# A third slot in the ring of raw products of a fused embedding and CIN tower

## What was changed

`RAW_RING` goes from 2 to 3. `prod` grows by one slot of 128 x 2 x 512 float32; a P slot's raw product goes to the place given by its number modulo three, and VectorE waits for the subtraction of three P slots before instead of two. The orders of all engines, the instructions and the rings of `p_hi` and `p_lo` stay as they are.

```diff
 N_RING = 4
-RAW_RING = 2
+RAW_RING = 3
 P_RING = 4
 D_RING = 4
```

## The computation

```python
e = stack([tbl_f[ids[:, f]] for f in range(39)], axis=1)        # (2048, 39, 16)
h = x = e
for i, S in enumerate([128, 128, 128]):
    Wr = Ws[i].reshape(39, h.shape[1], S)
    out = relu(einsum('bfd,bgd,fgs->bsd', x, h, Wr) + bs[i][None, :, None])
    if i != 2:
        h, direct = out[:, :64], out[:, 64:]
    else:
        direct = out
    outs.append(direct)
z = sum(concatenate(outs, axis=1), axis=-1)                     # (2048, 256)
h = maximum(concatenate([z, dense_ctx], axis=1) @ W_top1 + b_top1, 0)
h = maximum(h @ W_top2 + b_top2, 0)
y = h @ W_top3
```

## Baseline

| | |
|---|---|
| time, median of 3 runs | 2565.95 us (2564.54 to 2567.2) |
| profiled execution: its time, its span | 2567.86 us, 2566.0 us |
| granted TensorE clock, mean | 0.993 of full speed |
| TensorE busy | 2419.5 us (94%) |
| VectorE busy | 2273.7 us (89%) |
| GpSimd busy | 1972.5 us (77%) |
| ScalarE busy | 1782.4 us (69%) |
| chain that ended last | POOL 58%, issue 22%, DVE 9%, ACT 6%, PE 3% |
| one p_lo subtraction on GpSimd | 2389 ns, 576 of them |
| one gather on GpSimd | 958 ns, 624 of them |
| one product of two tiles on VectorE | 1214 ns, 1024 of them |

### One profiled run, no edit

How to read it: one execution, slowest core, us unless ns; L and a number is a source line. 1 busy time by engine, 2 the same in 40 slices (tenths; PEclk the granted TensorE clock), 3 DMA queues, 4 the chain that set the end, 5 groups by cost and what they waited for, 6 DMA issues and landing times.

```text
span 2566.0 us, 32448 instructions
## 1 busy us (share of the span) xinstructions
PE 2419.5 (94%) x8188; PEld 1517.4 (59%) x8188; DVE 2273.7 (89%) x2500; ACT 1782.4 (69%) x2445; POOL 1972.5 (77%) x1207
## 2 busy tenths in 40 slices
PE   0699999999999999999999999999999999999999
PEld 0355565666656566666656666565666556566666
DVE  1679999999989999999999998999999899999994
ACT  1567777777767776767777676777777677677764
POOL 6768788787878878787887878788787887856560
PEclk9799999999999999999999999999999999999999
DMA  2544444443444444444444444444444444453330
GB/s 63 140 110 124 120 128 114 116 137 113 124 117 117 122 117 125 116 119 133 117 121 117 126 117 113 136 112 121 126 116 123 115 121 120 115 138 110 99 92 11
DMA packets 194592, 296.36 MB, mean 115 GB/s; under 512 B 41315, under 2 KB 55907, under 8 KB 194382
## 3 DMA queue, kind: packets, MB, share of 16 engines
q1 hardware_dynamic: 174582, 290.81, 40.6%
q0 software_dynamic: 19968, 5.15, 2.2%
q10 hardware_dynamic: 8, 0.01, 0.0%
HBM read 285.98 MB, written 9.84 MB: 115 GB/s over the span
## 4 chain that ended last, share of the span: by engine, by line
POOL 58%; issue 22%; DVE 9%; ACT 6%; PE 3%; DMA 1%; POOLq 0%; SPq 0%; DVEq 0%; ACTq 0%
POOL p_lo L486 36%; POOL emb L475 21%; DVE prod L829 5%; ACT p_hi L594 3%; ACT hid L564 2%; DVE d_lo L840 1%; PE acc L998 1%; DVE prod L809 1%; DVE stage L835 1%; DVE part L847 1%; ACT direct L577 0%; PE hid L1047 0%; PE hid L1049 0%; PE hid L1048 0%; PE acc L1063 0%
## 5 line engine op out<-in xcount | busy, mean ns | idle before, releaser
L486 POOL TENSOR_TENSOR p_lo<-prod,p_hi 128x1024 fp32r<-128x1024 f32 x576 | 1371.9, 2389 | 365.4 <-ACT p_hi L594 360.4
L829 DVE TENSOR_TENSOR prod<-hid,x_copy 128x1024 f32<-128x1024 f32 x1024 | 1227.2, 1214 | 111.4 <-POOL p_lo L486 94.9
L998 PE MATMUL acc<-prod,w_sb 128*128 128x512 f32 (+1 forms) x2688 | 1229.5, 593 | 1.2 <-ACT direct L577 1.1
L594 ACT ACTIVATE p_hi<-prod 128x1024 fp32r<-128x1024 f32 x576 | 608.1, 1056 | 253.3 <-DVE prod L829 242.7
L998 PEld LDWEIGHTS acc<-prod,w_sb 128*128 128x128 f32 (+1 forms) x2688 | 504.3, 190 | 465.4 <-issue 426.3
L564 ACT ACTIVATE hid<-acc,b_sb 32x512 f32<-32x512 f32 x1024 | 659.7, 644 | 130.9 <-DVE prod L829 110.2
L475 POOL DMA_INDIRECT emb<-tbl_in,ids_tile x624 | 597.6, 958 | 157.7 <-issue 128.6
L998 PE MATMUL acc<-p_hi,w_hi 128*128 128x512 f32 x1152 | 555.5, 482 | 19.6 <-ACT direct L577 11.2
L602 ACT ACTIVATE d_hi<-stage 128x512 fp32r<-128x512 f32 x512 | 305.7, 597 | 289.9 <-DVE stage L835 281.8
L998 PE MATMUL acc<-p_hi,w_lo 128*128 128x512 f32 x1152 | 452.4, 393 | 0.0
L998 PE MATMUL acc<-p_lo,w_hi 128*128 128x512 f32 x1152 | 366.3, 399 | 62.2 <-POOL p_lo L486 61.7
(11 more groups left out here) (67 smaller groups left out, 725.6 us busy)
## 6 DMA issues: line engine op xcount, KB each, us to landing
x_copy<-x_scratch SPq DMA_DIRECT2D x1280, 128.0 KB, 2.9
x_shift<-x_scratch SPq DMA_DIRECT2D x441, 234.0 KB
emb<-tbl_in,ids_tile POOLq DMA_INDIRECT x624
x_scratch<-x_t SPq DMA_DIRECT2D x64, 78.0 KB
x_scratch<-x_t SPq DMA_DIRECT2D x64, 40.0 KB
z_scratch<-z SPq DMA_DIRECT2D x32, 64.0 KB
x_copy<-w_split_in SPq DMA_DIRECT2D x1, 1664.0 KB
x_copy<-z_scratch SPq DMA_DIRECT2D x2, 768.0 KB, 5.8
```

The lines of the kernel that those rows point to most:

```text
L486: nc.gpsimd.tensor_tensor(p_lo[:, at, :, :], prod[:, pos, :, :], p_hi[:, at, :, :].bitcast(F32), ALU.subtract).then_inc(lo_ready, 1)
L594: nc.scalar.activation(p_hi[:, index % P_RING, :, :], prod[:, pos, :, :], ACT.Copy).then_inc(hi_ready, 1)
L829: nc.vector.tensor_tensor(prod[:, slot, :, :], left.unsqueeze(1).to_broadcast([P, PAIR, COLS]), x_copy[:, r % XC, pair * PAIR:(pair + 1) * ...
L998: return nc.tensor.matmul(bank, w, rhs, start=first, stop=last)
```

## Measured

New time over old: 0.9726, so faster.

The kernel with three raw slots takes 2496.44 us (median of 4 runs, 2495.24 to 2497.21) against 2566.48 us for two: ratio 0.9726, 95% interval 0.9714 to 0.9738. It is 70 us faster, 2.7%; 2528 us were forecast, in a range of 2514 to 2556.

A forecast was written before the change was run, and what follows sets the result against it. TensorE's 48.9 us idle for p_lo bounded the gain (2517 us), with 45 us from matmul pace as second bound. A fifth taken back for gathers left 38 us gained: 2528 us, range 2514 to 2556.

The forecast's parts named there:

- the right wait: VectorE's 1.44 us idle before the third P slot's product at 1257.63; the third slot removes it, starting VectorE about 1.4 us earlier.
- GpSimd comes from its gathers: At the block's end GpSimd subtracts two remainders only after its gathers, from 1255.24; VectorE multiplies when the first is done.
- the bound of 48.9 us: TensorE's idle time for p_lo from 240 to 2300 us; at most this goes, 2566 - 48.9 = 2517 us.
- The second bound: TensorE's 0.3007 us per matmul with gathers falls to 0.2941 without; 2060 us shorten by 2.2% or 45 us.
- The fifth taken back for the gathers: GpSimd's remaining gathers still delay some p_lo where it had no gap; a fifth taken back, leaving 38 us gained.
- The way to the other side: GpSimd's queue sets the rate, p_hi ring delays ScalarE's reads; 0.2 us a block gives 2579 us; slower 0.03.

## Looking back

### Why the forecast had the right sign and the right wait, but too small a size

**The cause of the result.** A P slot is a product that ScalarE rounds and GpSimd subtracts from, to give the remainder p_lo that TensorE multiplies too. VectorE had to wait, once a block, for GpSimd to finish with a raw product before it could write the third P slot of layer 1; so all that follows came late, and TensorE stood still ahead of p_lo. With the third slot in place and the old wait put back at this one product alone the kernel took 2560.1 us, against 2566.5 us with two slots and 2496.4 us with three; with the old wait put back everywhere but there it took 2510.3 us. So this wait, which the forecast had named (1.44 us at 1257.63), takes 64 of the 70 us when it alone is put back, and gives 56 when it alone is gone. That the time was lost ahead of p_lo shows when the same matmuls are paired in both traces: over 6555 of them the kernel before takes 64.0 us longer, 61.9 us of it in the steps that lead to a p_lo matmul.

**Why that product was late.** The forecast said: GpSimd comes from its gathers. That is half of it. With the gathers left out, two slots took 2524.5 us and three 2488.1 us, so the third slot still gave 36.4 us. VectorE then waited 0.4 us each time, and the timeline has ScalarE's reads of the layer's outputs (2.62 and 0.68 us) ahead of the first rounding of a block; no run moved these reads, so their part is read, not tested. Gathers in progress raise the wait to 1.44 us after the blocks with twelve gathers, and three late gathers raise it to 4.3 to 6.4 us. The forecast left the loop through ScalarE out; its sum did not need it, because it started from TensorE's whole idle time for p_lo, whatever made the product late.

**The step that failed: the bound of 48.9 us.** The forecast took TensorE's idle time for p_lo from the matmul row, called it the most that could go, and so held 2517 us for the fastest possible time. The term was too small: 64.0 us were lost over the stretch of 240 to 2230 us for which the row says 48.9 us before and 4.3 us after; the other 6 of the 70 us fall outside it. One stall shows why. The last matmul ahead of it is drawn 0.39 us long, though the next one normally starts 0.23 us later, so its modelled end covers the first 0.16 us of the stall; and the first p_lo matmul after it takes a longer step. The row says 0.98 us, the starts of the matmuls say 1.25 us. Over four blocks the row says 3.05 us, and four blocks became 4.23 us shorter (149.59 to 145.36 us). Stalls that are shorter than the overlap don't show in it at all: it has 61 waits where the weight loads have 69.

The weight-load row of the same waits errs to the other side, as a load starts a step of 0.23 us ahead of its matmul in undisturbed work and together with it after the stall (1285.53 and 1285.54): 1.40 us at that stall, 4.74 us over the four blocks, 78.1 us before and 6.4 us after. That its difference, 71.7 us from 240 to 2230 us, is so near the 70 us of the whole kernel is in part luck. It was the nearer of the two rows in every pair of runs, though:

| what changes (waits from 240 to 2230 us) | whole kernel | weight-load rows | matmul rows |
|---|---|---|---|
| two raw slots against three | 70.0 us | 71.7 us | 44.6 us |
| three, old wait put back at the third P slot of layer 1 | 63.7 us | 68.6 us | 41.4 us |
| three, old wait put back at the others | 13.9 us | 16.1 us | 6.8 us |
| two against three, gathers left out | 36.4 us | 38.9 us | 14.0 us |

The Trainium skill, page "Perfetto Trace Analysis", section "Identifying the Most-Contended Engine", says that matmul busy time is no good measure of the distance to the limit, as matmuls are pipelined, and that the arithmetic achieved and the share of time in weight loads should be used. As to the busy time the trace agrees: 2419.5 us before and 2397.2 us after for the same 8188 matmuls, so 22 us of waiting had counted as busy.

**The second bound, 45 us from the pace of matmuls,** failed in another way: it took a single stretch of 310 us with 1031 matmuls, which is the fullest of six such stretches. The six from 240 to 2100 us hold 6130 in 1860 us, 0.3034 us each; against the forecast's 0.2941 us that alone would have given 63 us. After the change it is 6336, 0.2936 us each: 3.2%, or 67 us of 2060 us. Two bounds seemed to confirm each other because each was some 20 us too small.

**The fifth taken back for the gathers** was right in kind. It was 10 us (a fifth off 48.9 us leaves 39 us, off 45 us 36 us; the forecast wrote 38 us). What the gathers still cost after the change is of that order: five waits of TensorE for p_lo are left, 4.3 us at the matmuls, and with the gathers left out the kernel with three slots is 8.3 us faster. On the row as it stood the term was some 5 us too large (10 against 4.3 us); most of the miss is the bound's.

**The way to the other side** that was named, GpSimd's queue as the limit and ScalarE's reads held by the p_hi ring, didn't come. GpSimd still waits 193.4 us for rounded products after the change (240.9 us before), so its queue doesn't set the rate, and ScalarE's waits for a free p_hi slot fell from 6.8 to 0.5 us. ScalarE does wait more for TensorE now, 61.0 us for the direct outputs of layer 2, but these are waits of an engine that no longer sets the pace.

**The repeated gap.** The Trainium skill, page "Perfetto Trace Analysis", section "Optimization Strategy", says that the same gap repeating over a stretch, on the engine that should be saturated, can mean too few buffers. The trace agrees: TensorE's waits for p_lo, 69 at its weight loads in a pattern of four blocks, went down to 5 with one slot more, and VectorE's 93 waits for a raw slot to 3.

### What to carry to other kernels

Measure a stall of a matmul engine from start to start, against the step between undisturbed matmuls. When the matmuls' ends are modelled and overlap, the idle time at the matmuls is too small (here 3.05 us in four blocks that lost 4.23 us) and that at the weight loads somewhat too large (4.74 us). Don't call either the most that can be won. Take a pace from a whole number of periods or from many stretches, never from one. To see what a ring of buffers is short of, put the old wait back at one product at a time on top of the bigger ring, and do the reverse too: that needs no new buffers and adds only waits.

### What was not expected of the hardware

The engines' own durations did not change: the product stays at 1214 ns, the subtraction at 2388 ns, and the granted clock at 0.994 (0.993 before), though the engines overlap more. Not expected were GpSimd's late gathers: between 240 and 2230 us three of them start only after 3.2 to 5.3 us of idle time behind another gather, in the kernel with two slots and in the one with three, at the same places of the work, and the profile shows nothing that GpSimd waited for. Their cause stays open. Not expected either was how waits join. With gathers, a wait taken away at one product came back at the other (1.45 and 0.46 us became 1.97 us), and the sum over four blocks stayed at 5.0 us; without gathers it didn't come back, and stayed at 0.4 us. That GpSimd set the pace in the first case fits its 58% of the chain that ended last, but was not tested.
